# Who scales the 128 x 128 edge targets: VectorE in blocks of eight from the seventh block on, ScalarE one by one before that

## The chip, the cores and the metric

One Trainium2 chip, one core of it. The metric is device microseconds of one execution of the whole program. A profile is one such execution, taken by the hardware profiler; its rows are in microseconds from the start of the span unless a unit stands beside them.

## What is computed

A graph network of two layers over 1250 nodes of 1024 features. The change lies in the very first step, which scatters 20000 weighted edges into a 1024 x 1024 matrix; all the rest (a routed feed-forward network, an attention over edges, a quantised feed-forward network) is untouched.

```python
def _L0_gnn_ref(x, nnz_weight, bias, edge_index):
    row, col = (edge_index[0], edge_index[1])
    W = jnp.zeros((OUTDIM, INDIM), dtype=nnz_weight.dtype).at[row, col].add(nnz_weight)
    return x @ W.T + bias
...
edge_index = jnp.stack([src, dst])
x = x + _L0_gnn_ref(_layernorm(x, axis=-1), edge_weight, L0_gnn_bias, edge_index)
x = x + _L0_ffn_ref(_layernorm(x, axis=-1)[None], ...)[0]
x = x + _L1_gnn_ref(_layernorm(x, axis=-1), edge_index, ...)
x = x + _L1_ffn_ref(_layernorm(x, axis=-1)[None], ...)[0]
```

## The kernel before

The matrix (`mix`, in SBUF) is built in `prepare` by one-hot products. It is cut into 32 classes of 128 rows (the high bits of an edge's `dst`) by 256 columns (the high bits of its `src`). The edges come in two batches of 80 columns of 125 edges. Each batch is sorted by class into slots of 128 edges, all of one class; a batch has 112 slots, in 14 blocks of eight, so there are 28 blocks, numbered 0 to 27 here, and 224 slots.

The sorting of a batch takes ten blocks of chunks. For each, VectorE makes two sets of one-hots (L521, L523), GpSimd multiplies one by the edges' keys (`give_keys`, L419, one instruction), ScalarE by the edges' weights (`weigh_chunks`, L602, eight instructions), and TensorE moves the edges to their slots (`move_chunks`, L681). The chunks of the second batch are interleaved with the first ten blocks of slots.

For each block of slots then:

- VectorE makes the target one-hots of eight slots, 128 x 1024, in the single buffer `target` (L540), and the source one-hots, 128 x 2048, in one of two buffers `source` (L544). Both compare a column of SBUF with `iota_ps`, which lies in PSUM. Before L544 it waits until TensorE is through with the block two before, whose `source` buffer it reuses.
- ScalarE scales each of the eight targets by the weights of its 128 edges (`weigh_slots`, L611), into one of two buffers `weighted`.
- TensorE multiplies (`multiply`, L692), slot by slot, into `product`, which holds two pairs of slots. In the profile a product of a slot stands as two rows, so a pair is four.
- ScalarE evicts a pair (`take_products`, L619) into `sums`, which holds two pairs too. It waits until GpSimd has added the pair before the last.
- GpSimd adds each slot to its class of `mix` (`add_slots`, L431), waiting for the eviction and for its own addition before.

From block 7 on, ScalarE also normalises one of the ten tiles of `x` per block (`normalise`, L623), TensorE turns it with eight transposes (`turn`, L702), and ScalarE copies the two halves of the result from PSUM (`take_turned`, L629), one block later. The two halves of the turned tile in PSUM are reused by the next tile, so a `turn` waits for the copies of the tile before.

Each engine has its queue, written out by hand at the end of its part of `prepare`, and the semaphores count slots, pairs and blocks. On ScalarE a block n of the first batch is `weigh_chunks`, `weigh_slots(n)`, `take_products(n-1)`, `normalise(n-7)`, `take_turned(n-8)`; in the second batch `weigh_slots` comes first, then the tile's two, then `take_products`. After the last addition all engines meet at a barrier, and the next function, `mix_and_route`, starts.

The constants and the body that the change and the steps speak of:

```python
def weigh_slots(a, i):
    n = a * SLOT_BLOCKS + i
    act.wait_ge(targets, n + 1)
    after(act, products, STEP * (n - 1))
    for k in range(STEP):
        s = i * STEP + k
        nc.scalar.mul(weighted[:, n % 2, k, :], target[:, k, :], sorted_weight[:, a, s:s + 1]).then_inc(scaled, 1)
```

Of the kernel before, what the change touches and what calls it, by code (L numbers as in the profile page):

```python
# [6 lines left out]
F16 = mybir.dt.float16  # L7
# [33 lines left out]
BJ = EJ // BATCHES  # L41
# [3 lines left out]
WS = 112  # L45
STEP = 8
CHUNK_BLOCKS = BJ // STEP
SLOT_BLOCKS = WS // STEP
assert (BJ * EP + CLASSES * (P - 1)) // P <= WS and WS % STEP == 0 and BJ % STEP == 0

# [244 lines left out]
def prepare(nc, c, raw, x, src, dst, weight, edge_rows, token_rows, scratch, normal, mixing, mix):  # L295
# [3 lines left out]
    with ExitStack() as ctx:  # L299
# [5 lines left out]
        so_far = scratch[0:EP, 3 * STEP * SB:3 * STEP * SB + CLASSES * BJ]  # L305
        member = scratch[0:EP, 3 * STEP * SB + CLASSES * BJ:3 * STEP * SB + CLASSES * BJ * 3 // 2].bitcast(F16)
# [9 lines left out]
        slot_class = sb("slot_class", [1, BATCHES, WS], I32)  # L316
        position = sb("position", [EP, BATCHES, BJ])
        position_i = sb("position_i", [EP, BATCHES, BJ], I32)
        lane = sb("position_lane", [EP, BATCHES, BJ])
        slot = sb("position_slot", [EP, BATCHES, BJ])  # L320
        whole_i = sb("position_whole_i", [EP, 2, BATCHES, BJ], I32)
        at_lane = sb("at_lane", [EP, 2, STEP, P])
        at_slot = sb("at_slot", [EP, 2, STEP, WS])
        value = sb("slot_value", [EP, 2, STEP, 2, WS])
        sorted_i = sb("sorted_key_i", [P, BATCHES, 3, WS], I32)
        sorted_row = sb("sorted_row", [P, BATCHES, 2, WS])
        sorted_weight = sb("sorted_weight", [P, BATCHES, WS])
# [51 lines left out]
        FIRST_TILE = NT // 2 + 2  # L379
        OWNERS = 2 * BATCHES * CLASSES  # L380
        block = ctx.enter_context(nc.Block())
# [20 lines left out]
        def _(pool):  # L402
# [10 lines left out]
            def give_keys(a, i):  # L413
                n = a * CHUNK_BLOCKS + i
                pool.wait_ge(slots, n + 1)
                after(pool, chunks, STEP * (n - 1))
                cols = slice(i * STEP, (i + 1) * STEP)
                keys = key[:, a * BJ + i * STEP:a * BJ + (i + 1) * STEP]
                nc.gpsimd.tensor_tensor(value[:, n % 2, :, 0, :], at_slot[:, n % 2, :, :], spread(keys, 2, WS),  # L419
                                        ALU.mult).then_inc(keyed, 1)  # L420

            def add_slots(a, i):
                for k in range(STEP):
                    s = i * STEP + k
                    g = a * WS + s
                    owner_class = pool.value_load(slot_class[0:1, a, s:s + 1], min_val=0, max_val=CLASSES - 1)
# [7 lines left out]
            for i in range(CHUNK_BLOCKS):  # L434
                give_keys(0, i)
# [3 lines left out]
            for i in range(1, SLOT_BLOCKS):  # L439
                if i <= CHUNK_BLOCKS:  # L440
# [6 lines left out]
            add_slots(0, SLOT_BLOCKS - 1)  # L447
            pool.wait_ge(classes_ready, 2)
            for i in range(SLOT_BLOCKS):
# [3 lines left out]
        def _(dve):  # L453
# [17 lines left out]
            def count_rows(a):  # L471
                link(nc.vector.tensor_tensor(cube(member), spread(class_f[:, a * BJ:(a + 1) * BJ], 1, CLASSES),
                                             spread(c.iota[0:EP, 0:CLASSES], 2, BJ), ALU.is_equal))
                link(nc.vector.tensor_tensor_scan(so_far, c.ones[0:EP, 0:1].broadcast_to([EP, CLASSES * BJ]), member,
                                                  0.0, ALU.mult, ALU.add))
                link(nc.vector.tensor_copy(ends[:, 1:CLASSES + 1], cube(so_far)[:, :, BJ - 1]))
# [25 lines left out]
            def place_batch(a):  # L502
                mine = cube(so_far)
                link(nc.vector.tensor_tensor(mine, mine, spread(start[0:EP, :], 2, BJ), ALU.add))
                link(nc.vector.tensor_tensor(mine, mine, cube(member), ALU.mult))
                link(nc.vector.tensor_reduce(position[:, a, :], mine.rearrange("p c j -> p j c"), AX.X, ALU.add))
                link(nc.vector.tensor_scalar(position[:, a, :], position[:, a, :], -1.0, None, ALU.add))
                link(nc.vector.tensor_copy(position_i[:, a, :], position[:, a, :]))
                nc.vector.tensor_scalar(whole_i[:, 0, a, :], position_i[:, a, :], P - 1, None, ALU.bitwise_and)
                link(nc.vector.tensor_scalar(whole_i[:, 1, a, :], position_i[:, a, :], 7, None, ALU.arith_shift_right))  # L510
                nc.vector.tensor_copy(lane[:, a, :], whole_i[:, 0, a, :])
                link(nc.vector.tensor_copy(slot[:, a, :], whole_i[:, 1, a, :]))

            def one_hots_of_chunks(a, i):
                n = a * CHUNK_BLOCKS + i
                cols = slice(i * STEP, (i + 1) * STEP)
# [4 lines left out]
                nc.vector.tensor_tensor(at_slot[:, n % 2, :, :], spread(slot[:, a, cols], 2, WS),  # L521
                                        spread(iota_ps[0:EP, 0:WS], 1, STEP), ALU.is_equal).then_inc(slots, 1)
                nc.vector.tensor_tensor(at_lane[:, n % 2, :, :], spread(lane[:, a, cols], 2, P),  # L523
                                        spread(iota_ps[0:EP, 0:P], 1, STEP), ALU.is_equal).then_inc(lanes, 1)

            def unpack(a):
                dve.wait_ge(chunks, (a + 1) * BJ)
                link(nc.vector.tensor_copy(sorted_i[:, a, 0, :], sorted_ps[:, a, 0:WS]))
                nc.vector.tensor_copy(sorted_weight[:, a, :], sorted_ps[:, a, WS:2 * WS])
                nc.vector.tensor_scalar(sorted_i[:, a, 1, :], sorted_i[:, a, 0, :], 8, None, ALU.arith_shift_right)  # L530
                link(nc.vector.tensor_scalar(sorted_i[:, a, 2, :], sorted_i[:, a, 0, :], RC - 1, None, ALU.bitwise_and))
                link(nc.vector.tensor_copy(sorted_row[:, a, :, :], sorted_i[:, a, 1:3, :]))
                dve.sem_inc(unpacked, 1)

            def one_hots_of_slots(a, i):
                n = a * SLOT_BLOCKS + i
                cols = slice(i * STEP, (i + 1) * STEP)

                after(dve, scaled, STEP * n)
                nc.vector.tensor_tensor(target, spread(sorted_row[:, a, 0, cols], 2, SB),  # L540
                                        spread(iota_ps[:, 0:SB], 1, STEP), ALU.is_equal).then_inc(targets, 1)

                after(dve, products, STEP * (n - 1))
                nc.vector.tensor_tensor(source[:, n % 2, :, :], spread(sorted_row[:, a, 1, cols], 2, RC),  # L544
                                        spread(iota_ps[:, 0:RC], 1, STEP), ALU.is_equal).then_inc(sources, 1)

            def read_owners(a):
                dve.wait_ge(owners_turned, a + 1)
                nc.vector.tensor_copy(slot_class[:, a, :], totals[0:1, OWNERS + a * WS:OWNERS + (a + 1) * WS]
# [13 lines left out]
            for i in range(CHUNK_BLOCKS):  # L563
# [10 lines left out]
            for i in range(1, SLOT_BLOCKS):  # L574
                if i <= CHUNK_BLOCKS:
# [14 lines left out]
            for i in range(SLOT_BLOCKS):  # L590
# [3 lines left out]
        def _(act):  # L594
            def weigh_chunks(a, i):
                n = a * CHUNK_BLOCKS + i
# [3 lines left out]
                for k in range(STEP):  # L600
                    j = a * BJ + i * STEP + k
# [1376 lines left out]
```

## Time and profile before

| what | value |
|---|---|
| median of 3 runs | 1823.91 us (1823.85 to 1824.92) |
| time of the profiled execution | 1824.89 us |
| its span, first to last instruction | 1822.9 us |
| mean granted TensorE clock | 0.924 |
| busy in the span: PE / DVE / ACT / POOL | 1493.4 / 1129.6 / 613.1 / 839.7 us |
| additions to `mix` (L431), first to last start | 101.7 to 354.9 us |

The share of a busy engine over the whole span says little of one stage, so the stage from 100 to 356 us is read by its own rows: which engine's instructions stand without a gap, and what ended the gaps of the one that sets the pace. POOL is GpSimd, DVE is VectorE, ACT is ScalarE, PE is TensorE. A granted clock of 1.00 is 2.4 GHz, and 0.50 is 1.2 GHz.

### The profile page before, as it was taken

To read this page: it belongs to the slowest core of one execution; us is meant where nothing else is said; L and a number is where in the kernel's file an instruction comes from. 1 tells how busy PE (TensorE), PEld (TensorE's weight loads), DVE (VectorE), ACT (ScalarE), POOL (GpSimd) and SP (SyncE) were. 2 spreads that over 40 slices of the span, in tenths; PEclk is the share of its full clock that TensorE was granted. 3 is DMA by queue.
4 is the path that set the end of the run, shared out by engine and by line. 5 is a ranking of instruction groups with operands and counts; after the bars stand their busy time and mean duration, and the time that the engine had idled before them with its cause. 6 is when DMAs were issued, how large, how long until landed. Compare 5 with 4: busy or idle time off the path is not lost. (4 is left out here: it accounts for less than half of the span.)

```text
span 1822.9 us, 25309 instructions
## 1 busy us (share of the span) xinstructions
PE 1493.4 (82%) x6811; PEld 918.9 (50%) x6861; DVE 1129.6 (62%) x2293; ACT 613.1 (34%) x1855; POOL 839.7 (46%) x1041
## 2 busy tenths in 40 slices
PE   2577766699992999999994757998999999679998
PEld 1566644344462444444443644666666666345554
DVE  8896334389961111112114857899888989379895
ACT  1367665301110000000001214666666667311110
POOL 2267667621103777672002337777777776000000
PEclk9888888899995999999997988999999999689999
DMA  8000000132215866666203212212222133200001
GB/s 322 1 1 1 1 1 1 40 116 58 67 28 184 297 220 222 213 209 218 102 23 118 72 45 61 58 58 57 54 57 58 58 53 40 110 9 12 35 23 44
DMA packets 61126, 152.41 MB, mean 84 GB/s; under 512 B 15737, under 2 KB 26992, under 8 KB 60918
## 3 DMA queue, kind: packets, MB, share of 16 engines
q1 hardware_dynamic: 28950, 91.81, 14.0%
q0 software_dynamic: 17664, 37.51, 8.9%
q10 hardware_dynamic: 14432, 22.16, 3.7%
q8 instruction: 35, 0.57, 0.1%
q14 instruction: 45, 0.37, 0.1%
HBM read 116.83 MB, written 34.43 MB: 83 GB/s over the span
## 5 line engine op out<-in xcount | busy, mean ns | idle before, releaser
L1124 PE MATMUL hidden_ps<-ixing_and_expert_weights,token_turned 128*128 x544 | 238.4, 596 | 0.4 <-issue 0.3
L1453 POOL DMA_INDIRECT left_of_edge<-left_rows,gather_index x200 | 192.3, 962 | 86.6 <-issue 47.2
L1082 POOL DMA_INDIRECT edge_rows<-edge_row,address x160 | 188.5, 1178 | 80.7 <-issue 67.9
L431 POOL TENSOR_TENSOR mix<-mix,ixing_and_expert_weights 128x256 f32 x224 | 162.4, 725 | 78.3 <-POOL mix L431 50.9
L692 PE MATMUL slot_product<-ixing_and_expert_weights 128*128 128x256 f32 x448 | 137.7, 455 | 73.6 <-ACT ixing_and_expert_weights L619 70.7
L1556 ACT ACTIVATE edge_value<-left_of_edge,edge_value 128x64 f32<-128x64 f32 x800 | 195.8, 336 | 0.1
L1198 DVE TENSOR_TENSOR expert_hidden<-hidden_ps,expert_bias 128x512 f32<-128x512 f32 x17 | 11.8, 691 | 260.1 <-PE hidden_ps L1124 260.1
L1124 PEld LDWEIGHTS hidden_ps<-ixing_and_expert_weights,token_turned 128*128 128x128 f32 x544 | 102.8, 192 | 124.2 <-issue 124.2
L692 PEld LDWEIGHTS slot_product<-ixing_and_expert_weights 128*128 128x128 f32 x448 | 95.2, 225 | 110.5 <-ACT ixing_and_expert_weights L611 57.8
L879 PE MATMUL node_product<-mix,ixing_and_expert_weights 128*128 128x512 f32 x320 | 143.8, 605 | 6.0 <-PEq L99 6.0
L1488 DVE TENSOR_REDUCE slot_best<-score_spread_ps 128x4 f32<-128x512 f32 x200 | 136.6, 684 | 4.7 <-PE score_spread_ps L1613 4.6
L1628 PE MATMUL message_ps<-left_of_edge,ident 128*128 128x256 f32 x400 | 122.6, 389 | 0.0
L1144 PE MATMUL result_ps<-expert_weight,hidden_turned 128*128 x272 | 119.6, 593 | 1.5 <-DVE hidden_turned L1211 1.5
L1459 POOL TENSOR_TENSOR weighted_message<-leaky_message,att_rows 128x1024 f32<-128x1024 f32 x50 | 117.7, 2353 | 5.5 <-DVE leaky_message L1496 4.2
L1651 PE MATMUL edge_sum_ps<-edge_value,edge_member 128*128 128x260 f32 x400 | 117.6, 444 | 1.2 <-DVE weighted_total L1522 1.2
L1626 PE MATMUL message_ps<-right_parts,edge_member_turned 128*128 x600 | 102.0, 279 | 9.0 <-DMA left_of_edge<-left_rows,gather_index 5.6
L879 PEld LDWEIGHTS node_product<-mix,ixing_and_expert_weights 128*128 128x128 f32 x320 | 61.0, 195 | 77.0 <-issue 77.0
L1613 PE MATMUL score_spread_ps<-edge_score_rows,row_select 48*128 48x128 bf16 x800 | 80.1, 221 | 22.4 <-issue 22.0
L544 DVE TENSOR_TENSOR ixing_and_expert_weights<-sorted_row,iota_ps 128x2048 f32<-128x2048 f32 x28 | 64.0, 2285 | 47.6 <-PE slot_product L692 47.6
L619 ACT COPY ixing_and_expert_weights<-slot_product 128x512 f32<-128x512 f32 x112 | 63.7, 582 | 88.5 <-POOL mix L431 71.5
L1651 PEld LDWEIGHTS edge_sum_ps<-edge_value,edge_member 128*128 128x128 f32 x400 | 82.4, 217 | 20.0 <-ACT edge_value L1556 2.0
L1163 ACT ACTIVATE expert_hidden<-expert_hidden 128x512 f32<-128x512 f32 x17 | 10.7, 629 | 238.3 <-DVE expert_hidden L1198 238.3
(320 smaller groups left out, 2701.8 us busy)
## 6 DMA issues: line engine op xcount, KB each, us to landing
ixing_and_expert_weights<-in_L_ffn_w SPq DMA_DIRECT2D x8, 4096.0 KB, 16.8
expert_weight<-in_L_ffn_w SPq DMA_DIRECT2D x8, 2048.0 KB, 9.9
token_rows<-mix SPq DMA_DIRECT2D x17, 512.0 KB, 14.0
slot_token<-token_rows ACTq DMA_DIRECT2D x17, 512.0 KB, 3.7
expert_rows<-expert_result ACTq DMA_DIRECT2D x17, 512.0 KB, 6.1
expert_bias<-in_L_ffn_b SPq DMA_DIRECT2D x16, 512.0 KB, 16.3
x_nodes<-in_x SPq DMA_DIRECT2D x9, 512.0 KB
out<-x_nodes SPq DMA_DIRECT2D x9, 512.0 KB
```

Source lines behind the costliest of these rows:

```text
L431: nc.gpsimd.tensor_tensor(mine, mine, sums[:, g // 2 % 2, g % 2:g % 2 + 1, :], ALU.add).then_inc(added, 1)
L692: pe.matmul(product[:, g // 2 % 2, g % 2, :], weighted[:, n % 2, k, :], source[:, n % 2, k, :], start=True, stop=True).then_inc(products, 1)
L879: ins = pe.matmul(mixed_ps[:, t % 2, cols], mixing[:, t, b, :], mix[:, b, cols], start=(b == 0), stop=(b == KT - 1))
L1082: pool.indirect_dma_start(out=edge_rows, out_offset=bass.IndirectOffsetOnAxis(ap=raw.address[:, j:j + 1], axis=0), in_=raw.row[:, j, :], i ...
L1124: ins = pe.matmul(hidden_ps[:, j, cols], token_turned[:, j, k, :], weight1[:, buffer, k, cols], start=(k == 0), stop=(k == KT - 1))
L1144: ins = pe.matmul(result_ps[:, half, :], hidden_turned[:, j, k, :], weight2[:, buffer, k, cols], start=(k == 0), stop=(k == HB - 1))
L1453: pool.indirect_dma_start(out=left[:, j, k, :], out_offset=None, in_=left_rows, in_offset=bass.IndirectOffsetOnAxis(ap=index[:, j, k:k + 1 ...
L1459: nc.gpsimd.tensor_tensor(weighted[:, j % B2, :, :], leaky[:, j % B2, :, :], spread(c.att_rows[:], 1, SLOTS), ALU.mult).then_inc(S.weighte ...
L1488: nc.vector.tensor_reduce(slot_best[:, j, :, k], spread_ps[:, k % 2, :, :], AX.X, ALU.max).then_inc(S.slot_maxed, 1)
L1556: ins = nc.scalar.mul(value[:, j % B2, k, h, 0:HW], left[:, j, k, h * HW:(h + 1) * HW], value[:, j % B2, k, h, HW:HW1])
L1628: ins = pe.matmul(z_ps[:, k, :], c.ident[:], left[:, j, k, :], start=False, stop=True)
L1651: ins = pe.matmul(sum_ps[:, 0:NH * HW1], member[:, j, k, :], value[:, j % B2, k, :, :].rearrange("p h d -> p (h d)"), start=(k == 0), stop ...
```

## The change

From block 6 (`LATE = 6`) on, VectorE itself scales the targets: behind the one-hots of a block's targets it waits for their end and multiplies all eight at once, 128 x 1024, by the weights of the block. ScalarE's `weigh_slots` runs for blocks 0 to 5 alone. Constants and tiles are rewritten so that the two batches could have different sizes, but both stay at 80 columns and 112 slots. The queues of ScalarE and TensorE are rewritten as one loop over the 28 blocks.

```diff
+LATE = 6
...
             def one_hots_of_slots(a, i):
...
-                after(dve, scaled, STEP * n)
-                nc.vector.tensor_tensor(target, spread(sorted_row[:, a, 0, cols], 2, SB),
-                                        spread(iota_ps[:, 0:SB], 1, STEP), ALU.is_equal).then_inc(targets, 1)
+                after(dve, scaled, STEP * min(n, LATE))
+                after(dve, scaled_late, n - LATE)
+                one_hot = nc.vector.tensor_tensor(target, spread(sorted_row[:, 0, cols], 2, SB),
+                                                  spread(iota_ps[:, 0:SB], 1, STEP), ALU.is_equal)
 
                 after(dve, products, STEP * (n - 1))
-                nc.vector.tensor_tensor(source[:, n % 2, :, :], spread(sorted_row[:, a, 1, cols], 2, RC),
+                if n < LATE:
+                    one_hot.then_inc(targets, 1)
+                else:
+                    link(one_hot)
+                    nc.vector.tensor_tensor(weighted[:, n % 2, :, :], target, spread(sorted_weight[:, cols], 2, SB),
+                                            ALU.mult).then_inc(scaled_late, 1)
+                nc.vector.tensor_tensor(source[:, n % 2, :, :], spread(sorted_row[:, 1, cols], 2, RC),
                                         spread(iota_ps[:, 0:RC], 1, STEP), ALU.is_equal).then_inc(sources, 1)
...
# ScalarE's queue
-            weigh_slots(0, 0)
-            for i in range(1, SLOT_BLOCKS):
-                if i <= CHUNK_BLOCKS:
-                    weigh_chunks(1, i - 1)
-                weigh_slots(0, i)
-                take_products(0, i - 1)
...
+            for n in range(sum(SLOT_BLOCKS)):
+                if 1 <= n <= CHUNK_BLOCKS[1]:
+                    weigh_chunks(1, n - 1)
+                if n < LATE:
+                    weigh_slots(n)
+                if n >= 1:
+                    take_products(n - 1)
+                t = n - FIRST_TILE
...
+                if 0 <= t < NT:
+                    normalise(t)
+                if 1 <= t <= NT:
+                    take_turned(t - 1)
+            take_products(sum(SLOT_BLOCKS) - 1)
...
# TensorE's queue
+            def multiply(n):
                 pe.wait_ge(sources, n + 1)
+                after(pe, scaled_late, n - LATE + 1)
                 for k in range(STEP):
                     g = n * STEP + k
-                    pe.wait_ge(scaled, g + 1)
+                    after(pe, scaled, min(g + 1, LATE * STEP))
...
-            multiply(0, 0)
-            for i in range(1, SLOT_BLOCKS):
-                if i <= CHUNK_BLOCKS:
-                    move_chunks(1, i - 1)
-                multiply(0, i)
-                if FIRST_TILE <= i:
-                    turn(i - FIRST_TILE)
...
+            for n in range(sum(SLOT_BLOCKS)):
+                if 1 <= n <= CHUNK_BLOCKS[1]:
+                    move_chunks(1, n - 1)
+                if 0 <= n - FIRST_TILE < NT:
+                    turn(n - FIRST_TILE)
+                multiply(n)
```

TensorE's queue before, from block 10 to block 12 (`sorted_ps` is the moving of chunks, `slot_product` the products of a block, `mixing_turned_ps` the transposes of a tile):

```order
L681 MATMUL sorted_ps<-slot_value,at_lane 128x224 x8
L692 MATMUL slot_product<-mixing_and_expert_weights 128x256 x8
L702 MATMUL mixing_turned_ps<-ident,expert_bias 128x128 x8
L692 MATMUL slot_product<-mixing_and_expert_weights 128x256 x8
L702 MATMUL mixing_turned_ps<-ident,expert_bias 128x128 x8
L692 MATMUL slot_product<-mixing_and_expert_weights 128x256 x8
L702 MATMUL mixing_turned_ps<-ident,expert_bias 128x128 x8
```

And now, the same three blocks:

```order
L690 MATMUL sorted_ps<-slot_value,at_lane 128x224 x8
L711 MATMUL mixing_turned_ps<-ident,expert_bias 128x128 x8
L701 MATMUL slot_product<-mixing_and_expert_weights 128x256 x8
L711 MATMUL mixing_turned_ps<-ident,expert_bias 128x128 x8
L701 MATMUL slot_product<-mixing_and_expert_weights 128x256 x8
L711 MATMUL mixing_turned_ps<-ident,expert_bias 128x128 x8
L701 MATMUL slot_product<-mixing_and_expert_weights 128x256 x8
```

In blocks 7 to 13 the transposes of a tile have moved from behind the products of the block to ahead of them; in blocks 14 to 16 they were ahead already.

ScalarE's queue before, in blocks 9 and 10 (`slot_value` is the weighing of chunks, the activation with `sorted_weight` the scaling of targets, the copy of `slot_product` the evictions, `expert_bias` the memory in which a tile is normalised):

```order
L602 ACTIVATE slot_value<-at_slot,weight_in 125x112 x8
L611 ACTIVATE mixing_and_expert_weights<-mixing_and_expert_weights,sorted_weight 128x128 x8
L619 COPY mixing_and_expert_weights<-slot_product 128x512 x4
L623 ACTIVATE expert_bias<-x_nodes,mixing_shift,mixing_inverse 128x1024
L629 COPY mixing_and_expert_weights<-mixing_turned_ps 128x512 x2
L602 ACTIVATE slot_value<-at_slot,weight_in 125x112 x8
L611 ACTIVATE mixing_and_expert_weights<-mixing_and_expert_weights,sorted_weight 128x128 x8
L619 COPY mixing_and_expert_weights<-slot_product 128x512 x4
```

And now, the same two blocks:

```order
L620 ACTIVATE slot_value<-at_slot,weight_in 125x112 x8
L636 COPY mixing_and_expert_weights<-slot_product 128x512 x4
L640 ACTIVATE expert_bias<-x_nodes,mixing_shift,mixing_inverse 128x1024
L646 COPY mixing_and_expert_weights<-mixing_turned_ps 128x512 x2
L620 ACTIVATE slot_value<-at_slot,weight_in 125x112 x8
L636 COPY mixing_and_expert_weights<-slot_product 128x512 x4
```

The eight scalings of each block are gone; nothing else of ScalarE's order has changed here.

VectorE's queue now, in blocks 8 and 9 (`at_slot` and `at_lane` are the one-hots of chunks; the row with `iota_ps` and 128x1024 the targets, that with 128x2048 the sources):

```order
L530 TENSOR_TENSOR at_slot<-position_slot,iota_ps 125x896
L532 TENSOR_TENSOR at_lane<-position_lane,iota_ps 125x1024
L551 TENSOR_TENSOR mixing_and_expert_weights<-sorted_row,iota_ps 128x1024
L559 TENSOR_TENSOR mixing_and_expert_weights<-mixing_and_expert_weights,sorted_weight 128x1024
L561 TENSOR_TENSOR mixing_and_expert_weights<-sorted_row,iota_ps 128x2048
L530 TENSOR_TENSOR at_slot<-position_slot,iota_ps 125x896
L532 TENSOR_TENSOR at_lane<-position_lane,iota_ps 125x1024
L551 TENSOR_TENSOR mixing_and_expert_weights<-sorted_row,iota_ps 128x1024
L559 TENSOR_TENSOR mixing_and_expert_weights<-mixing_and_expert_weights,sorted_weight 128x1024
L561 TENSOR_TENSOR mixing_and_expert_weights<-sorted_row,iota_ps 128x2048
```

The row at L559 is new, one per block from block 6 on. It is the only one of the five that has no operand in PSUM: target and weights both lie in SBUF.

## Rows read from the trace of the kernel before

**Rows 1.** Instructions grouped by line, 0 to 480 us: busy, mean of one, idle before.

```profile
L431 POOL TENSOR_TENSOR mix<-mix,ixing_and_expert_weights 128x256 f32 x224 | 162.4, 725 | 78.3 <-POOL mix L431 50.9 <-ACT ixing_and_expert_weights L619 26.9 <-PE sorted_ps L681 0.5
...
L611 ACT ACTIVATE ixing_and_expert_weights<-ixing_and_expert_weights,sorted_weight 128x128 f32<-128x128 f32 x224 | 68.4, 392 | 24.3 <-DVE ixing_and_expert_weights L540 24.3
```

**Rows 2.** Timeline of POOL: first additions of blocks, last of all (start, duration).

```profile
160.35 0.73 POOL L431 TENSOR_TENSOR mix<-mix,ixing_and_expert_weights 128x256 f32 x1
...
182.65 0.73 POOL L431 TENSOR_TENSOR mix<-mix,ixing_and_expert_weights 128x256 f32 x1 [2.53 <-ACT ixing_and_expert_weights L619]
...
194.33 0.72 POOL L431 TENSOR_TENSOR mix<-mix,ixing_and_expert_weights 128x256 f32 x1 [2.48 <-ACT ixing_and_expert_weights L619]
...
244.94 0.73 POOL L431 TENSOR_TENSOR mix<-mix,ixing_and_expert_weights 128x256 f32 x1 [6.24 <-ACT ixing_and_expert_weights L619]
...
270.55 0.73 POOL L431 TENSOR_TENSOR mix<-mix,ixing_and_expert_weights 128x256 f32 x1 [0.24 <-POOL mix L431]
...
354.87 0.72 POOL L431 TENSOR_TENSOR mix<-mix,ixing_and_expert_weights 128x256 f32 x1 [0.24 <-POOL mix L431]
```

**Rows 3.** Waits, 150 to 360 us: total, times, longest.

```profile
POOL mix L431 <- ACT ixing_and_expert_weights L619: 22.0, 9, 6.2
```

**Rows 4.** Timeline of ACT between the last eviction of block 8 and block 9.

```profile
186.44 0.58 ACT L619 COPY ixing_and_expert_weights<-slot_product 128x512 f32<-128x512 f32 x1 [1.43 <-POOL mix L431]
186.93 1.24 ACT L623 ACTIVATE expert_bias<-x_nodes,mixing_shift,mixing_inverse 128x1024 f32<-128x1024 f32 x1
188.07 1.06 ACT L629 COPY ixing_and_expert_weights<-mixing_turned_ps 128x512 f32<-128x512 f32 x2
189.01 2.35 ACT L602 ACTIVATE slot_value<-at_slot,weight_in 125x112 f32<-125x112 f32 x8
191.25 2.44 ACT L611 ACTIVATE ixing_and_expert_weights<-ixing_and_expert_weights,sorted_weight 128x128 f32<-128x128 f32 x8
193.58 0.57 ACT L619 COPY ixing_and_expert_weights<-slot_product 128x512 f32<-128x512 f32 x1
```

**Rows 5.** Timeline of PE: a turn and products after an idle stretch, and later.

```profile
239.52 1.94 PE L702 MATMUL mixing_turned_ps<-ident,expert_bias 128*128 128x128 f32 x8 [5.82 <-ACT ixing_and_expert_weights L629]
241.25 3.50 PE L692 MATMUL slot_product<-ixing_and_expert_weights 128*128 128x256 f32 x8
...
246.71 1.04 PE L702 MATMUL mixing_turned_ps<-ident,expert_bias 128*128 128x128 f32 x8
...
194.30 3.75 PE L692 MATMUL slot_product<-ixing_and_expert_weights 128*128 128x256 f32 x8 [4.09 <-ACT ixing_and_expert_weights L619]
```

**Rows 6.** Stretch, busy (instructions) of PE, PEld, DVE, ACT, POOL; granted TensorE clock; DMA.

```profile
239.00:245.00 6.00, 5.32 (x17) 4.25 (x18) 3.44 (x3) 5.98 (x15) 0.06 (x1) 0.54 0.00 0
245.00:250.00 5.00, 4.23 (x23) 3.50 (x24) 2.29 (x1) 2.30 (x6) 3.80 (x6) 1.00 0.00 0
```

**Rows 7.** Timeline of DVE: the sources of block 19 start.

```profile
272.26 2.29 DVE L544 TENSOR_TENSOR ixing_and_expert_weights<-sorted_row,iota_ps 128x2048 f32<-128x2048 f32 x1 [1.54 <-PE slot_product L692]
```

**Rows 8.** VectorE and GpSimd side by side: timelines, and one line's durations in ns.

```profile
149.19 1.68 POOL L419 TENSOR_TENSOR slot_value<-at_slot,key 125x896 f32<-125x896 f32 x1
149.26 1.65 DVE L586 SCALAR_TENSOR_TENSOR mixing_shift<-mixing_moments,mixing_inverse 128x10 f32<-128x10 f32 x1 [5.19 <-POOL mixing_inverse L446]
...
361.42 2.35 POOL L819 TENSOR_TENSOR x_nodes<-x_nodes,bias_rows 128x1024 f32<-128x1024 f32 x1 [4.77 <-DMA bias_rows<-in_L_gnn_bias]
361.73 2.40 DVE L111 TENSOR_TENSOR_SCAN weight_level<-edge_all_one,weight_quantiser_ratio 125x160 f32<-125x160 f32 x1
363.74 2.53 POOL L819 TENSOR_TENSOR x_nodes<-x_nodes,bias_rows 128x1024 f32<-128x1024 f32 x1
364.05 2.57 DVE L111 TENSOR_TENSOR_SCAN weight_level<-edge_all_one,weight_quantiser_ratio 125x160 f32<-125x160 f32 x1
...
L111 DVE TENSOR_TENSOR_SCAN weight_level<-edge_all_one,weight_quantiser_ratio x10: 457/459/2568, 361.7 to 371.3; 125x160 f32<-125x160 f32 x10
```

**Rows 9.** VectorE's instructions of one shape with two operands in SBUF.

```profile
L1704 DVE TENSOR_TENSOR weight_quantiser_ratio<-raw_weight,weight_quantiser_inverse 128x1024 f32<-128x1024 f32 x4 | 4.9, 1226 | 0.1
```

More of the change, by code:

```diff
@@ L44 @@
 CLASSES = (D // P) * (D // RC)
-WS = 112
+WS = (112, 112)
 STEP = 8
-CHUNK_BLOCKS = BJ // STEP
-SLOT_BLOCKS = WS // STEP
-assert (BJ * EP + CLASSES * (P - 1)) // P <= WS and WS % STEP == 0 and BJ % STEP == 0
+CHUNK_BLOCKS = [n // STEP for n in BJ]
+SLOT_BLOCKS = [n // STEP for n in WS]
+LATE = 6
+assert sum(BJ) == EJ and all((j * EP + CLASSES * (P - 1)) // P <= w and j % STEP == 0 and w % STEP == 0 for j, w in zip(BJ, WS))
 class Shared:
@@ L433, in _ @@
             pool.wait_ge(keys_ready, 1)
-            for i in range(CHUNK_BLOCKS):
+            for i in range(CHUNK_BLOCKS[0]):
                 give_keys(0, i)
@@ L438, in _ @@
             pool.wait_ge(classes_ready, 1)
-            for i in range(1, SLOT_BLOCKS):
-                if i <= CHUNK_BLOCKS:
+            for i in range(1, SLOT_BLOCKS[0]):
+                if i <= CHUNK_BLOCKS[1]:
                     give_keys(1, i - 1)
@@ L446, in _ @@
                     nc.gpsimd.tensor_tensor(inverse[:], variance[:], half_power[:], ALU.pow).then_inc(inverses, 1)
-            add_slots(0, SLOT_BLOCKS - 1)
+            add_slots(0, SLOT_BLOCKS[0] - 1)
             pool.wait_ge(classes_ready, 2)
-            for i in range(SLOT_BLOCKS):
+            for i in range(SLOT_BLOCKS[1]):
                 add_slots(1, i)
@@ L524, in one_hots_of_chunks @@
+                nc.vector.tensor_tensor(at_lane[:, n % 2, :, :], spread(lane[:, cols], 2, P),
                                         spread(iota_ps[0:EP, 0:P], 1, STEP), ALU.is_equal).then_inc(lanes, 1)
             def unpack(a):
[L527 to L530, printed above, removed]
@@ L562, in _ @@
             find_owners(0)
-            for i in range(CHUNK_BLOCKS):
+            for i in range(CHUNK_BLOCKS[0]):
                 one_hots_of_chunks(0, i)
@@ L573, in _ @@
             dve.wait_ge(x_loaded, 16 * NT)
-            for i in range(1, SLOT_BLOCKS):
-                if i <= CHUNK_BLOCKS:
+            for i in range(1, SLOT_BLOCKS[0]):
+                if i <= CHUNK_BLOCKS[1]:
                     one_hots_of_chunks(1, i - 1)
@@ L589, in _ @@
             unpack(1)
-            for i in range(SLOT_BLOCKS):
+            for i in range(SLOT_BLOCKS[1]):
                 one_hots_of_slots(1, i)
@@ L706, in _ @@
             turn_owners(0)
-            for i in range(CHUNK_BLOCKS):
+            for i in range(CHUNK_BLOCKS[0]):
                 move_chunks(0, i)
@@ L710, in _ @@
             turn_owners(1)
-            multiply(0, 0)
-            for i in range(1, SLOT_BLOCKS):
-                if i <= CHUNK_BLOCKS:
-                    move_chunks(1, i - 1)
-                multiply(0, i)
-                if FIRST_TILE <= i:
-                    turn(i - FIRST_TILE)
-            for i in range(SLOT_BLOCKS):
-                if i + SLOT_BLOCKS - FIRST_TILE < NT:
-                    turn(i + SLOT_BLOCKS - FIRST_TILE)
-                multiply(1, i)
+            for n in range(sum(SLOT_BLOCKS)):
[4 more added lines that the diff above has]
+                multiply(n)
 def load_expert(engine, e, weight, w, bias, b, loaded):
```

152 lines of the change are left out of this document (73 added, 79 removed).

## The prediction

> **What bounds the kernel now.** The busy shares of the whole span don't decide this; the change lies within one stage of some 255 us, so I read that stage. First the groups by line: GpSimd's 224 additions to `mix` take 725 ns each, 162.4 us in all, and the idle time ahead of them is put down to the addition before and to ScalarE's evictions [rows 1]. Then GpSimd's timeline. An addition follows the one before at a distance of 0.24 us, so a block of eight takes 8 x (0.725 + 0.24) = 7.7 us at best. From the first addition of block 17 to the last of all there are 87 such steps in 354.87 - 270.55 = 84.3 us, 0.97 each [rows 2]: there GpSimd alone sets the pace, and no help to another engine can gain anything. Ahead of that it waits. Blocks 6 to 16 take 270.55 - 160.35 = 110.2 us [rows 2]. Their floor is eight blocks of 7.7 and three (those followed by `give_keys`, 1.68 us [rows 8], less some 0.2 of gap that it fills) of 9.2, together 89.4. The difference of 20.8 agrees with the waits on evictions from 150 us on, 22.0 us in nine of them, less the usual 0.24 each [rows 3]. So 20.8 us is all that a faster ScalarE could bring.
>
> Last, what ScalarE does between two blocks, in its timeline [rows 4]. The last eviction of block 8 starts at 186.44, which is 3.79 after that block's first addition [rows 2], since it waits for the fourth addition. Then come a tile, two copies, the weighing of chunks and the eight scalings, 191.25 to 193.58, and the next eviction; GpSimd goes on 0.75 later, at 194.33 [rows 2]. The chain from block to block is thus 3.79 + 7.14 + 0.75 = 11.68 us, against a floor of 9.2.
>
> **What the change takes away.** 22 blocks lose eight scalings on ScalarE, 2.33 us each time (191.25 to 193.58 [rows 4]). In blocks 17 to 27 that was hidden under the additions and is worth nothing. In the chain above 11.68 becomes 9.35, still 0.15 over the floor. That holds for the ways from block 7 to 8 and 8 to 9; from 6 to 7 there are no copies yet, and the floor of 9.2 decides. From block 9 on the 2.24 us of chunks (189.01 to 191.25 [rows 4]) are gone too: ScalarE would be through after 3.79 + 2.57 + 0.75 = 7.1, below the floor of 7.7.
>
> **What is late next** is TensorE. Its order now has a tile's transposes ahead of the block's products, in blocks 7 to 13 too. The transposes need the tile and the copies of the tile before, whose first half is read by 188.07 + 0.53 = 188.6, 2.2 us after the last eviction starts [rows 4]. Eight transposes took 1.94 us and a pair of products 3.50 / 2 = 1.75 in a stretch with a granted clock of 0.54, behind an idle stretch of 5.8 us; in the next stretch, at 1.00, the transposes took 1.04 [rows 5, 6]. The other products behind a long idle stretch, 4.09 us, took 3.75 / 2 = 1.88 per pair [rows 5]; at the upper level I take half, 0.98. So the chain over TensorE is 3.79 + 2.2 + 1.94 + 1.75 + 0.75 = 10.4 us at the lower level (1.2 GHz) and 3.79 + 2.2 + 1.04 + 0.98 + 0.75 = 8.8 at the upper (2.4 GHz). TensorE is done with a block some 1.7 us after its first addition [rows 7, 2], and waits for the tile until 6.0: 4.3 us idle, as long as the stretches that ended low. I take 10.4 for five of the six ways from block 10 to 16, 8.8 for one, and 8.8 from 9 to 10, where the moving of chunks fills the idle stretch.
>
> Sum from block 6 to 17: 9.2 + 2 x 9.35 + 8.8 + 5 x 10.4 + 8.8 + 7.7 = 105.2 us, against 110.2: **5.0 us gained**, of the 20.8. All at the upper level it is 9.2 + 18.7 + 7 x 8.8 + 7.7 = 97.2, a gain of 13.0; all six at the lower 106.8, a gain of 3.4.
>
> **What the change adds.** VectorE gets 22 multiplications of 128 x 1024, about 1.23 us, the duration of the nearest form [rows 9]. VectorE has room: two instructions of some 1.2 us [rows 9] and one of 2.29 [rows 7] for a late block of 7.7, and in the blocks of 9.2 two of some 1.2 more, for the chunks. Its wait for TensorE's products of the block two before now stands ahead of the multiplication and the sources; behind it are queued the next chunks and targets, needed more than 5 us later. So on VectorE the cost is nothing.
>
> The price is on GpSimd. The new instruction reads two operands from SBUF, which none of VectorE's other work in a block does. Where such an instruction met one of GpSimd's, the rows show that they don't run together. A product of 128 x 10 elements, started at 149.26 beside `give_keys`, took 1.65 us and ended with it at 150.9. Later, scans of 457 ns took 2.40 and 2.57 us each, ending 0.4 behind GpSimd's addition, and the next addition took 2.53 us in place of 2.35 [rows 8]. Each engine waits for the other, in turn.
>
> So how much does GpSimd lose per multiplication? There a scan of 0.46 us cost an addition 0.18, so 0.28 of it was free. For 1.23 that leaves 0.95; and of the gap of 0.24, in which GpSimd wants nothing, most is free too, which leaves 0.7. If the multiplication starts in the middle of that gap, up to 1.0 is lost. I take 0.75. Bounds: by the ratio of the scan, 0.18 / 0.46 of 1.23 less the gap, it is 0.25; without any head start, 1.23 less the gap, 0.99. The Trainium skill (SBUF — State Buffer, Who interferes with whom) says that VectorE with two SBUF inputs and a GpSimd instruction that reads SBUF exclude each other for the whole of the instruction, whichever starts first. By it alone the price would be 0.99, and the sum below 16 x 0.99 - 5.0 = 10.8 us slower; that they exclude each other, the rows bear out, while the next addition there lost less than the scan's length.
>
> Where does it fall? VectorE is let go by TensorE's last product of a block, 272.26 - 270.55 = 1.7 us after that block's first addition [rows 7, 2], within the second or third addition. The multiplication for block n falls into block n-2, so into blocks 4 to 25, and ahead of the fourth addition, on which the whole chain hangs. In blocks 4 to 9 and 16 to 25 it is paid in full: 16 x 0.75 = **12.0 us lost**. In blocks 10 to 15 TensorE, at the lower level, ends its last pair some 1.4 us later; then the multiplication delays additions behind the fourth, and the chain has 10.4 - 7.7 = 2.7 us to spare. I take those six as hidden.
>
> **The sum:** +12.0 - 5.0 = **+7.0 us**. The profiled execution took 1824.9 us, 2.0 more than its span and 1.0 above the median of the runs. So the changed kernel is at 1831.9 by that execution, and its median at 1823.9 + 7.0, or **1831 us**. About 0.2%, 3.6 us, can be told from no change.
>
> **Rivals.**
> - *The multiplication does not hold GpSimd up.* For it: additions stay at 725 ns beside all of VectorE's one-hots. Against: those read `iota_ps` from PSUM, and the rows with two SBUF operands show a wait on both sides. Then only the gain is left, 5.0 us, or 3.4 to 13.0: 1819 us, from 1811 to 1820.5. This is the case on the other side; it decides as soon as the price is below 5.0 / 16 = 0.3 us per multiplication. Some of these lie within 0.2%.
> - *TensorE stays at the upper level.* Then 13.0 us are gained, but the multiplication is ahead of the fourth addition everywhere: 22 x 0.75 = 16.5. The sum is +3.5: 1827.4 us, at the edge of what can be told. With a price of 0.6 it is +0.2.
> - *Full price and lower level.* 22 x 0.99 - 3.4 = +18.4: 1842 us. It takes TensorE being early enough for the fourth addition even at the lower level, against the 1.4 us above.
> - *The transposes don't hold the products up at all*: with 20.8 gained and 16.5 lost, -4.3: 1819.6. The queue is in order, so I see little for it.
>
> **How the numbers follow.** My forecast and its surroundings (+4 to +16): 0.52; upper level with a middling price, within 0.2%: 0.22; no or little holding up: 0.14; transposes free: 0.06; full price: 0.06. Slower by over 0.2% then has 0.58, within 0.2% 0.22, faster 0.20. The range of 1816 to 1840 leaves out the strongest gains (more than 8 us) and the full price.
>
> **What would show it.** Right: 22 multiplications with a mean above 1.23 us, some up to 1.9, each beside an addition; an addition per block, in blocks 4 to 25, of up to 1.4 us or a start that much later; the distance of blocks past block 17 at 8.4 in place of 7.7; waits of GpSimd on evictions at 1 to 3 us from block 10 to 16, with TensorE's products behind the transposes ending them; none from block 7 to 9 over 0.4. Wrong: additions that keep a step of 0.965 us beside the multiplications; or blocks 10 to 16 at 7.7 apart.

## The result and the profile after

The changed kernel took 1860.8 us in the median of four runs (1857.3 to 1863.3) against 1823.9: a ratio of 1.0201, with an interval of 1.0183 to 1.022. It is slower, as forecast, but by 36.9 us where 7.0 were forecast, and outside the range of 1816 to 1840. The profiled execution took 1863.25 us, 1.9 more than its span. Its page begins so; of part 3 the two queues that carry instructions follow (before: 35 and 45 packets).

```profile
span 1861.4 us, 25198 instructions
...
q8 instruction: 35, 0.57, 0.1%
q14 instruction: 70, 0.57, 0.1%
```

First the stage of slots, whose work the change moves. The groups by line, 100 to 367 us (busy, mean of one, idle before):

```profile
L437 POOL TENSOR_TENSOR mix<-mix,ixing_and_expert_weights 128x256 f32 x224 | 179.7, 802 | 72.7 <-POOL mix L437 50.2 <-ACT ixing_and_expert_weights L636 21.9 <-PE sorted_ps L690 0.5
...
L559 DVE TENSOR_TENSOR ixing_and_expert_weights<-ixing_and_expert_weights,sorted_weight 128x1024 f32<-128x1024 f32 x22 | 30.7, 1395 | 88.1 <-PE slot_product L701 88.0
```

GpSimd's additions have grown from 162.4 us to 179.7 [rows 1]: 17.3 over 22 new multiplications is 0.79 each. The multiplications themselves take 1.40 us in the mean, not 1.23 [rows 9]: seven of the 22 take 1.57 to 1.77, so both sides wait. GpSimd's timeline, with the first additions of blocks 6, 10, 11, 12, 16 and 17, the fourth of blocks 10 and 11, and the last of all:

```profile
160.62 0.72 POOL L437 TENSOR_TENSOR mix<-mix,ixing_and_expert_weights 128x256 f32 x1
...
201.63 0.72 POOL L437 TENSOR_TENSOR mix<-mix,ixing_and_expert_weights 128x256 f32 x1 [1.30 <-ACT ixing_and_expert_weights L636]
...
204.52 1.42 POOL L437 TENSOR_TENSOR mix<-mix,ixing_and_expert_weights 128x256 f32 x1 [0.24 <-POOL mix L437]
...
212.66 0.73 POOL L437 TENSOR_TENSOR mix<-mix,ixing_and_expert_weights 128x256 f32 x1 [2.80 <-ACT ixing_and_expert_weights L636]
...
215.56 1.42 POOL L437 TENSOR_TENSOR mix<-mix,ixing_and_expert_weights 128x256 f32 x1 [0.24 <-POOL mix L437]
...
223.86 0.72 POOL L437 TENSOR_TENSOR mix<-mix,ixing_and_expert_weights 128x256 f32 x1 [2.89 <-ACT ixing_and_expert_weights L636]
...
265.45 0.72 POOL L437 TENSOR_TENSOR mix<-mix,ixing_and_expert_weights 128x256 f32 x1 [2.17 <-ACT ixing_and_expert_weights L636]
...
274.15 0.72 POOL L437 TENSOR_TENSOR mix<-mix,ixing_and_expert_weights 128x256 f32 x1 [0.24 <-POOL mix L437]
...
365.40 0.72 POOL L437 TENSOR_TENSOR mix<-mix,ixing_and_expert_weights 128x256 f32 x1 [0.24 <-POOL mix L437]
```

From block 6 to 17 it takes 113.5 us (before 110.2 [rows 2]), from there to the last addition 91.25 (before 84.3). In each of the blocks 4 to 25 one addition is held up; in 10, 11, 13, 14 and 15 it is the fourth (1.42 us instead of 0.73 in blocks 10 and 11), in 12 the fifth. The chain from block 10 to 11 can be followed on three engines, ScalarE first, then VectorE, then TensorE:

```profile
206.03 0.58 ACT L636 COPY ixing_and_expert_weights<-slot_product 128x512 f32<-128x512 f32 x1 [2.04 <-POOL mix L437]
206.51 1.24 ACT L640 ACTIVATE expert_bias<-x_nodes,mixing_shift,mixing_inverse 128x1024 f32<-128x1024 f32 x1
207.65 1.06 ACT L646 COPY ixing_and_expert_weights<-mixing_turned_ps 128x512 f32<-128x512 f32 x2
211.90 0.58 ACT L636 COPY ixing_and_expert_weights<-slot_product 128x512 f32<-128x512 f32 x1 [3.19 <-PE slot_product L701]
```

```profile
203.60 1.76 DVE L559 TENSOR_TENSOR ixing_and_expert_weights<-ixing_and_expert_weights,sorted_weight 128x1024 f32<-128x1024 f32 x1 [4.39 <-PE slot_product L701]
```

```profile
208.37 1.94 PE L711 MATMUL mixing_turned_ps<-ident,expert_bias 128*128 128x128 f32 x8 [4.80 <-ACT ixing_and_expert_weights L646]
210.10 4.28 PE L701 MATMUL slot_product<-ixing_and_expert_weights 128*128 128x256 f32 x15
```

The multiplication at 203.60 holds the fourth addition up; the last eviction, which waits for that addition, starts at 206.03, 4.40 us after the block's first addition (forecast 3.79). Then come, as forecast, tile, copies, transposes of 1.94 us, products, eviction, addition: 11.0 us from block to block, forecast 10.4. The transposes ran at a granted clock of 0.50, the lower level of 1.2 GHz (stretch, busy time and instructions of PE, PEld, DVE, ACT, POOL; clock; DMA):

```profile
208.30:210.30 2.00, 1.93 (x9) 1.96 (x10) 0.39 (x1) 0.41 (x1) 1.26 (x2) 0.50 0.02 4
```

That is the stage: the next function's first instruction on VectorE comes at 367.2 us instead of 356.6, 10.6 later. From the first addition to the last it is 11.6 (264.8 against 253.2), as the first comes 1.1 earlier. That instruction, before and after:

```profile
356.63 0.07 DVE L934 MEMSET token_all_one<- 128x10 f32 x1 [18.35 <-PEq L99]
```

```profile
367.19 0.07 DVE L938 MEMSET token_all_one<- 128x10 f32 x1 [18.76 <-PEq L100]
```

The greater part of the loss lies over 700 us further on, in the attention loop, of which the change touches no line. The last group of messages is summed by `edge_sum_ps`, the gathers begin the function. Before, in the views of the two tiles (least, median and greatest duration in ns, first and last start):

```profile
L1453 POOL DMA_INDIRECT left_of_edge<-left_rows,gather_index x200: 942/946/1044, 1077.8 to 1529.5; - x100
...
L1651 PE MATMUL edge_sum_ps<-edge_value,edge_member x400: 382/383/802, 1129.1 to 1579.1; 128*128 128x260 f32 x134
```

And after:

```profile
L1457 POOL DMA_INDIRECT left_of_edge<-left_rows,gather_index x200: 942/946/1094, 1090.5 to 1572.0; - x100
...
L1655 PE MATMUL edge_sum_ps<-edge_value,edge_member x400: 382/383/802, 1141.0 to 1620.3; 128*128 128x260 f32 x134
```

From the first gather to the last sum: 501.3 us before, 529.8 after. In what follows this is the length of the loop. So of the 38.5 us between the spans 10.6 arise in the stage of slots, 2.1 between it and the first gather (12.7 there), **28.5 in the loop**, and -2.7 behind it.

What the loop waits for: VectorE's timeline at two successive starts of a round (six groups of edges each), before:

```profile
1350.25 1.22 DVE L1543 TENSOR_REDUCE edge_score<-weighted_message 128x16 f32<-128x1024 f32 x1 [0.28 <-issue]
...
1405.89 1.22 DVE L1543 TENSOR_REDUCE edge_score<-weighted_message 128x16 f32<-128x1024 f32 x1 [0.28 <-issue]
```

And after:

```profile
1317.06 1.22 DVE L1547 TENSOR_REDUCE edge_score<-weighted_message 128x16 f32<-128x1024 f32 x1 [4.12 <-issue]
...
1380.61 1.22 DVE L1547 TENSOR_REDUCE edge_score<-weighted_message 128x16 f32<-128x1024 f32 x1 [4.16 <-issue]
```

`edge_score` is the first thing that VectorE does in a round, right behind the jump back. After, it idles over 4 us there and the profile names nothing that it waits for ("issue"). VectorE has little to spare in the loop: it is busy for 222.2 of the 250 us from 1250 to 1500 before, and for 200.7 after (TensorE for 227.4 and 213.5), in the table of stretches:

```profile
1250.00:1500.00 250.00, 227.38 (x1710) 155.28 (x1735) 222.20 (x643) 169.27 (x586) 192.17 (x268) 0.97 0.25 55
```

```profile
1250.00:1500.00 250.00, 213.52 (x1566) 145.55 (x1589) 200.73 (x586) 154.18 (x531) 176.29 (x244) 0.92 0.20 52
```

The DMA queues from 1260 to 1530 us, inside the loop, say what it may be: the queue of instructions moved one packet before, and 21 after.

```profile
q14 instruction: 1, 0.01, 0.0%
```

```profile
q14 instruction: 21, 0.17, 0.2%
```

Two of the 21 move while VectorE idles ahead of 1317.06, from 1312.9 to 1317.1 us; in the like stretch before, 1345 to 1350.3, none does:

```profile
q14 instruction: 2, 0.02, 1.4%
```

**The theory**, formed here: the change lengthens VectorE's program ahead of the loop, by 22 multiplications, 22 waits of each for its one-hot, and 21 second waits (`scaled` beside `scaled_late`): 65 instructions, as counted in the two built programs. The loop, 312 of VectorE's instructions long, thus lies at another place in the stream of instructions, where a part of it has to be fetched again in each round. The Trainium skill (Runtime: NRT & Kernel Launch, Instruction fetch mechanics) says that engines other than TensorE hold two blocks of 256 instructions, and that a taken branch to a target outside them waits for a fetch. The rivals: the lower granted clock (0.92 against 0.97 above), or something that the stage leaves behind.

### The profile page after: what moved, and what is told of

Its sections match the earlier page's. It is cut to its first block and busy times, and to the rows that moved or that the text cites. A ratio compares the mean times of both kernels' runs of the same rounds, so it can differ in the third digit from the quotient of the medians.

```text
span 1861.4 us, 25198 instructions
## 1 busy us (share of the span) xinstructions
PE 1507.4 (81%) x6811; PEld 924.9 (50%) x6861; DVE 1150.1 (62%) x2315; ACT 564.7 (30%) x1679; POOL 858.2 (46%) x1041
## 5 line engine op out<-in xcount | busy, mean ns | idle before, releaser
L437 POOL TENSOR_TENSOR mix<-mix,ixing_and_expert_weights 128x256 f32 x224 | 179.7, 802 | 72.7 <-POOL mix L437 50.2
L1202 DVE TENSOR_TENSOR expert_hidden<-hidden_ps,expert_bias 128x512 f32<-128x512 f32 x17 | 11.8, 691 | 259.7 <-PE hidden_ps L1128 259.7
L1655 PE MATMUL edge_sum_ps<-edge_value,edge_member 128*128 128x260 f32 x400 | 125.7, 468 | 1.6 <-ACT edge_value L1560 1.6
L1655 PEld LDWEIGHTS edge_sum_ps<-edge_value,edge_member 128*128 128x128 f32 x400 | 87.0, 228 | 22.5 <-ACT edge_value L1560 2.3
L271 POOL TENSOR_TENSOR last_inverse_deviation<-last_variance_eps,last_minus_half 128x1 f32<-128x1 f32 x10 | 5.5, 551 | 180.3 <-DVE last_variance_eps L240 180.3
L1614 PE MATMUL score_spread_ps<-big_ident,edge_outside 128*128 128x512 bf16 x151 | 61.0, 404 | 33.4 <-DVE slot_best L1492 23.0
```

Source lines behind the costliest of these rows:

```text
L1655: ins = pe.matmul(sum_ps[:, 0:NH * HW1], member[:, j, k, :], value[:, j % B2, k, :, :].rearrange("p h d -> p (h d)"), start=(k == 0), stop ...
```

## The experiments

Instructions were put in as waits that are already met, where VectorE has nothing to do; two of them make one instruction in the built program.

**Only the place of the loop: the kernel before with 65 instructions more.**

```diff
             for i in range(SLOT_BLOCKS):
                 one_hots_of_slots(1, i)
+            for _ in range(130):
+                dve.wait_ge(unpacked, 1)
```

> The kernel before, with 65 instructions more (pairs of waits that are already met) at the end of VectorE's program in the stage of slots, where it has nothing left to do; the stage itself is as before. Theory (place in the instruction stream): VectorE's stream is then as long ahead of the attention loop as in the changed kernel, so the loop gets the changed kernel's trouble without any of its work: stage within 1 us of before, loop 24 to 31 us longer, about 1852 us in all, and packets of the instruction queue in every round of the loop. Rival (the loop is longer because of the clock or of what the stage left behind, or by layout): loop as before, 1823 to 1827 us.

1846.4 us, ratio 1.0125 [1.0108, 1.0142]. The stage takes 252.5 us from its first addition to its last (before 253.2), the loop 527.5: 26.2 more, inside the forecast, though the total is 6 below the figure named. The loop's first gather and last sum, and the same wait in the list of waits of VectorE (total, times, longest):

```profile
L1455 POOL DMA_INDIRECT left_of_edge<-left_rows,gather_index x200: 945/949/1045, 1075.6 to 1554.1; - x100
...
L1653 PE MATMUL edge_sum_ps<-edge_value,edge_member x400: 382/383/801, 1127.1 to 1603.1; 128*128 128x260 f32 x134
```

```profile
DVE edge_score L1545 <- issue: 21.8, 6, 4.7
```

So the loop gets slower without any work of the change and with the other engines' programs as before, and the stage's leavings are out as a cause. From 1250 to 1500 us the granted clock is 0.92 here too, where it was 0.97 before. In all runs it is 0.92 to 0.93 with the stall and 0.95 to 0.98 without: the lower clock comes with the stall, and is no separate effect of the change.

**The same in the changed kernel, with 75 more** (150 waits behind `one_hots_of_slots(1, i)`, 140 instructions more than before).

> The changed kernel, with 75 instructions more at the same place, 140 more than before in all. Theory: the loop's place moves on past the bad stretch, its rounds fall back to the length they have before, and what is left is the stage's own loss: last addition at 364 to 367 us, loop 24 to 30 us shorter than in the changed kernel, 1833 to 1837 us in all. Rival (the loop suffers from something else of the change): still 1859 to 1864 us.

1839.1 us, ratio 1.0083 [1.0065, 1.0102]. The loop is back at 501.6, its wait on issue at 1.0 us in all, and the last addition starts at 364.9. The total is 2 us above the forecast: on the way from the stage to the first gather it loses 4.0 us against before, the changed kernel 2.1. Where those arise was not settled.

**The same 75 behind the loop**, at the end of VectorE's program in `attend`.

> The changed kernel with the same 75 instructions put behind the attention loop instead of ahead of it. Theory (the loop's place counts, not how many instructions there are): loop as slow as in the changed kernel, 1858 to 1867 us. Rival (the number of instructions in the program, or chance between builds): about 1839 us.

1867.3 us (one run), with a loop of 525.0. The total is 0.3 above the range: from the last sum to the end of the span it takes 8.8 us longer than in the changed kernel, where the instructions now stand. So 75 instructions that don't move the loop don't mend it, and the rival falls.

**Where are the bad places?** Three lengths more in the kernel before: 64 waits (32 instructions) and 246 (123) at the place of the first experiment; and 512 (256) at the start of VectorE's program for the experts, without and with the 130.

> The kernel before with 32 instructions more at the end of VectorE's program in the stage of slots, half of the 65. Theory (the loop either fits at its place or does not): one of two levels and nothing between, loop of about 501 us and 1819 to 1827 in all, or loop of 526 to 531 us and 1844 to 1853 in all. Rival (each instruction more costs its share): loop of about 514 us, 1833 to 1838 in all.

> The kernel before with 123 instructions more at the end of the stage of slots. Theory: a loop of 312 instructions that must lie in two blocks of 256 has some 55 bad places of 256; 32 more was good and 65 bad, so the bad places end before 121, and 123 is good: loop about 501 us, 1820 to 1828 in all. Rival (the bad stretch is wider than that sum says): loop 524 to 531 us, 1845 to 1853 in all.

> The kernel before with 256 instructions more, all at the start of VectorE's program for the experts, where it idles 44.7 us in the profile. The Trainium skill (Runtime: NRT & Kernel Launch, Instruction fetch mechanics) has an engine's instructions fetched in blocks of 256. Theory (what counts is where the loop lies against such blocks, so the place repeats): loop as before, about 501 us, 1820 to 1830 us in all. Rival (every place past some point of the stream is bad, or every lengthening by more than so much): loop 524 to 531 us, 1845 to 1855 in all.

> The kernel before with 321 instructions more, 65 at the end of the stage of slots and 256 at the start of the experts. Theory (the place repeats after 256): bad again, as with 65 alone, loop 524 to 531 us, 1845 to 1855 in all, with packets of the instruction queue in every round. Rival (no repeat): loop about 501 us, 1820 to 1830 in all.

```
instructions more   loop, us   whole, us
  0 (before)          501.3      1823.9
 32                   500.3      1824.1
 65                   527.5      1846.4
123                   503.7      1823.4
256                   502.2      1827.8
321                   526.1      1851.4
```

Each of these four (one run each) came out as the theory has it: two levels, and the bad one at 65 and again at 65 + 256. (With 256 the first gather comes some 3 us later, so both of the last totals are higher.) By the two blocks of 256 that the Trainium skill (Runtime: NRT & Kernel Launch, Instruction fetch mechanics) gives, a loop of 312 would not fit at 55 places of 256, an estimate from its figures. The runs agree: with 32 and 123 good and 65 bad, the bad places around 65 are at most 90. In the page of the profile the count of instruction packets follows, 46 for 32, 46 for 123, 47 for 256, and for 321:

```profile
q14 instruction: 73, 0.60, 0.1%
```

**Now the stage. The weights from PSUM**, in the kernel with the 75:

```diff
-                    nc.vector.tensor_tensor(weighted[:, n % 2, :, :], target, spread(sorted_weight[:, cols], 2, SB),
+                    nc.vector.tensor_tensor(weighted[:, n % 2, :, :], target, spread(sorted_ps[:, a, WS[a] + i * STEP:WS[a] + (i + 1) * STEP], 2, SB),
                                             ALU.mult).then_inc(scaled_late, 1)
```

> The one before this, with VectorE's multiplication reading the weights from PSUM, where they already lie, and not from their copy in SBUF. Theory (the two operands in SBUF are what hold GpSimd's additions up): the mean addition falls from 802 to 725 to 735 ns, that is 15 to 17 us of GpSimd's time; where additions bound the blocks (the last eleven) it comes back whole, last addition at 354 to 358 us and 1823 to 1828 us in all. Rival (any multiplication of that size holds them up, or they wait for the evictions): additions stay at 790 to 805 ns and the time at 1833 to 1837.

1820.4 us, ratio 0.9987 [0.9978, 0.9997], 3 to 8 below the forecast. The groups by line:

```profile
L437 POOL TENSOR_TENSOR mix<-mix,ixing_and_expert_weights 128x256 f32 x224 | 162.8, 727 | 73.6 <-POOL mix L437 50.9 <-ACT ixing_and_expert_weights L638 22.4
...
L559 DVE TENSOR_TENSOR ixing_and_expert_weights<-ixing_and_expert_weights,sorted_ps 128x1024 f32<-128x1024 f32 x22 | 26.9, 1221 | 78.0 <-PE slot_product L703 77.8
```

Both sides are back at their own durations, 727 and 1221 ns: the multiplication with one operand in PSUM does not hold GpSimd up, the same one with both in SBUF does. The stage from first to last addition falls from 262.9 us to 248.8, so the holding up cost 14.1; the expectation had allowed 7 to 11, as if it were paid in the last eleven blocks alone. Block 6 to 17 takes 105.8 us.

**The order on TensorE**, in the kernel with the 75:

```diff
+                multiply(n)
                 if 0 <= n - FIRST_TILE < NT:
                     turn(n - FIRST_TILE)
-                multiply(n)
```

> The changed kernel with the 75 instructions, and TensorE's transposes of a tile behind the block's products instead of ahead of them. Theory (transposes ahead of the products are what bounds blocks 7 to 16): first addition of block 6 to that of block 17 takes 96 to 106 us instead of 113.5, and the whole 1820 to 1829 us. Rival (TensorE has the same work either way, so the order does not matter): 111 to 115 us from block 6 to 17, 1832 to 1837 in all.

1825.3 us, ratio 1.0005 [0.9995, 1.0015]. Block 6 to 17 takes 99.5 us, both inside the forecast, and GpSimd's waits on evictions fall from 21.9 in the changed kernel to 5.7:

```profile
POOL mix L437 <- ACT ixing_and_expert_weights L638: 5.7, 6, 3.5
```

**The order alone**: `LATE = 28`, so that ScalarE scales every target and nothing of VectorE's work or length changes.

> The changed kernel with its constant LATE at 28, past the last block: ScalarE scales every target as before, VectorE has no multiplication, and only the order on TensorE and ScalarE is the changed one. VectorE's stream is as long as before. Theory: loop as before (no packets of the instruction queue in its rounds), additions 725 ns, and the transposes ahead of the products lie in a chain that ScalarE's scalings bound anyway: last addition at 353 to 360 us, 1821 to 1829 us in all. Rival (the order alone costs what it cost in the changed kernel, 13 us): last addition at 366 to 370, 1834 to 1838 us.

1827.0 us, ratio 1.0013 [1.0003, 1.0022]; the stage takes 254.7 us from first to last addition, 1.5 more than before. As long as ScalarE's scalings are in the chain, transposes ahead of the products cost almost nothing; once they are gone, 11.8 (262.9 to 251.1 in the two runs with the 75).

**All three mended**: weights from PSUM, products first, and the 75 instructions.

> The changed kernel with the weights read from PSUM, the transposes behind the products, and the 75 instructions that move the attention loop's place. Theory (the two losses of the stage are apart from each other): weights from PSUM alone brought the last addition 15.7 us forward, the order alone 13.3; together they can bring at most their sum, and where the additions of blocks 6 to 16 become the bound (5.8 us a block of work alone) less: last addition at 336 to 344 us, 1805 to 1815 us in all. Rival (both remove the same wait): last addition at 348 to 352 us, 1818 to 1824 in all.

1803.9 us, ratio 0.9889 [0.9872, 0.9906]: faster than both kernels, and 1 to 2 us better than the forecast. Stage 233.0, block 6 to 17 90.1, against the floor of 89.4 in the prediction. My expectation that the gains could at most add fell: 14.1 + 11.8 = 25.9, measured 29.9. With products first the additions bind from block 6 on and every one held up is paid: 251.1 - 233.0 = 18.1 for 22 multiplications. Some of them were hidden behind the chain before.

**The same without the 75.**

> The changed kernel with the weights from PSUM and the transposes behind the products, without the 75 instructions: VectorE's stream ahead of the attention loop is as long as in the changed kernel. Theory (the stage's gain and the loop's loss add): last addition at 332 to 337 us, loop 524 to 531 us, 1826 to 1834 us in all, slower than before although the stage is 21 us shorter. Rival (the instructions that were put in helped in another way): 1803 to 1810 us.

1826.9 us, ratio 1.0021 [1.0011, 1.0031], slower than before although its last addition starts 20.6 us earlier (334.3). The loop takes 525.7:

```profile
DVE edge_score L1547 <- issue: 21.1, 6, 4.5
```

## Why the prediction was wrong

- **The step that failed is the sum, which put everything behind the stage at nothing.** It set "+12.0 - 5.0 = +7.0" on the whole time. It read VectorE's cost off its idle time in the stage ("So on VectorE the cost is nothing") and did not count the 65 instructions that VectorE's program gains, nor ask what lies behind them in the stream. The loop's 28.5 us are a term that the sum did not have, and no rival either. Moving the loop on in the changed kernel brought its loss from 36.9 us to 16.0.
- **The gain of 5.0 us was nearly right, in part by luck.** Without the holding up the stage is 4.4 shorter than before (253.2 to 248.8), and block 6 to 17 takes 105.8 where 105.2 was worked out. TensorE was late next, at the lower level and with the transposes in front, as said: the transposes took 1.94 us for four of the six tiles ahead of blocks 11 to 16 in the changed kernel, and products first gained 11.8 us. But two errors in the sum offset each other. It took five of the ways from block 10 to 16 at 10.4 and one at 8.8; with the weights from PSUM all six took 10.2. (Its 0.98 for a pair of products is not half of 1.88, which is 0.94; nothing hangs on that.) The rival with free transposes falls.
- **The price of a multiplication was right, the number of those paid was not.** 0.79 us was measured, 0.75 taken. The Trainium skill (SBUF — State Buffer, Who interferes with whom) has the two exclude each other. The trace agrees, though an addition loses 0.79, less than the multiplication's own 1.22. But "I take those six as hidden" missed: five of the six held up the fourth addition, on which the chain hangs. With the 75, the ways from block 10 to 16 take 63.7 us with the weights in SBUF and 61.3 with them in PSUM, 2.4 where nothing was set. In all it is 14.1 us against 12.0, some 18 paid instead of 16.
- So the stage alone lost 9.7 to 11.6 us (from first to last addition, with the 75 and without) where 7.0 were forecast: inside the range. The 1.9 between the two lie in the ways from block 7 to 8 and 9 to 10. There one sign failed in the changed kernel: GpSimd waits 1.30 us on an eviction ahead of block 8, where no wait over 0.4 was forecast from 7 to 9. The rest of the loss was outside of what had been looked at.

## What to carry to other kernels

An edit that adds or removes instructions ahead of a loop moves that loop in its engine's stream; here 65 of them cost a loop of 312 some 26 us. With a long loop, count the instructions and look, in the profile after, for idle "issue" time at the loop's first instruction and for instruction packets inside the loop, before judging the edit by the total. When work is moved to VectorE beside GpSimd's additions, read one operand from PSUM where it already lies there: here that took the additions from 802 ns in the mean back to 727, where they had been at 725. And when a chain is shortened, put what everything waits for ahead of what only has to be done: the order that cost 1.5 us before the change cost 11.8 after it.

## What was unexpected of the hardware

- At the bad places VectorE idles 3.9 to 4.7 us at each jump back, and the loop of six rounds takes 24 to 28.5 us more. Five such waits are 20.5 to 21.8 us; the other 3 to 7, perhaps what they delay on other engines, were not traced. The Trainium skill (Runtime: NRT & Kernel Launch, Instruction fetch mechanics) calls the cost of crossing into a next block mostly hidden and has a taken branch out of the two blocks wait. The waits at the jump back in these runs fit the second, at the price above.
- The good and bad places repeat after 256 instructions: 65 and 321 bad, 0, 32, 123, 140 and 256 good.
- Left open: 1.5 to 4.5 us between the last addition and the first gather, in the four runs in which VectorE multiplies with both operands in SBUF (under 1 us with the weights in PSUM); and why GpSimd's held-up additions reach 1.6 to 1.8 us in some blocks and 1.42 to 1.51 in most.
